# A row table in HBM at a pitch of 1280 B instead of 1032 B

**Trace summary.** One profiled execution on the slowest core, in us unless ns is written; L12 is line 12 of the kernel. 1 busy time (PEld: TensorE's weight loads), 2 busy tenths in 40 slices (PEclk: granted clock), 3 DMA queues, 4 the chain that ended last, 5 costly groups with the idle time before them and its releaser, 6 DMA issues.

```text
span 871.4 us, 10106 instructions
## 1 busy us (share of the span) xinstructions
PE 614.9 (71%) x2587; PEld 459.6 (53%) x2626; DVE 504.7 (58%) x2337; ACT 533.8 (61%) x545; POOL 416.8 (48%) x453
## 2 busy tenths in 40 slices
PE   2637667676358677787787787878777874998665
PEld 2424444444036555666555565655565653776554
DVE  3447867766536365656645674664566563854563
ACT  2658878898856566665656566575666656535500
POOL 6323343431067555654565655445655544545440
PEclk9877987988557788777887777877877776867767
DMA  9999999999999999999999999999999999977421
GB/s 349 427 426 426 426 426 426 425 425 427 426 416 409 411 416 414 412 413 413 401 403 413 403 402 402 389 405 398 394 404 408 404 408 380 364 310 263 144 53 36
DMA packets 61164, 328.89 MB, mean 377 GB/s; under 512 B 10935, under 2 KB 11925, under 8 KB 27312
## 3 DMA queue, kind: packets, MB, share of 16 engines
q1 hardware_dynamic: 38016, 276.84, 77.3%
q0 software_dynamic: 17920, 42.46, 13.5%
q10 hardware_dynamic: 5168, 8.92, 2.8%
HBM read 319.62 MB, written 16.84 MB: 386 GB/s over the span
## 4 chain that ended last, share of the span: by engine, by line
DMA 58%; issue 15%; PE 12%; ACT 5%; DVE 5%; SPq 2%; POOL 2%; DVEq 1%; ACTq 0%; POOLq 0%
DMA adj_sb<-in_adj_dram 53%; PE pT L575 5%; DMA table<-arena 4%; ACT mask L431 4%; PE packed L532 2%; PE pT L582 2%; SPq L295 1%; PE pz L565 1%; POOL rstd L344 1%; PE pz L548 1%; PE pz L557 1%; ACT arena L446 1%; POOL arena L353 1%; DVE vals L704 1%; DVE arena L693 1%
## 5 line engine op out<-in xcount | busy, mean ns | idle before, releaser
L431 ACT ACTIVATE mask<-adj_sb 128x4096 uint8<-128x4096 int32 x128 | 463.2, 3619 | 240.2 <-DMA adj_sb<-in_adj_dram 233.8
L406 POOL DMA_INDIRECT arena<-table,idx x320 | 333.2, 1041 | 280.0 <-DVE idx L753 112.1
L575 PE MATMUL pT<-arena,wts 128*128 128x256 f32 x512 | 189.6, 550 | 0.3 <-DVE wts L805 0.3
L532 PE MATMUL packed<-mask,shifts 128*128 128x512 f16 x512 | 143.8, 412 | 39.7 <-ACT mask L431 37.1
L575 PEld LDWEIGHTS pT<-arena,wts 128*128 128x128 f32 x512 | 146.6, 294 | 32.4 <-issue 0.4
L565 PE MATMUL pz<-wexp,band 128*128 128x12 f32 x256 | 58.0, 361 | 100.4 <-ACT wexp L453 100.4
L805 DVE TENSOR_TENSOR wts<-ident,wexp 128x1024 f32<-128x1024 f32 x32 | 39.3, 1229 | 131.3 <-ACT wexp L453 131.2
L565 PEld LDWEIGHTS pz<-wexp,band 128*128 128x128 f32 x256 | 55.0, 317 | 103.0 <-ACT wexp L453 103.0
L516 PE MATMUL pz<-arena 128*128 128x256 f32 x256 | 76.4, 451 | 29.9 <-DVE arena L679 20.3
L532 PEld LDWEIGHTS packed<-mask,shifts 128*128 128x128 bf16 x512 | 51.6, 106 | 84.4 <-ACT mask L431 28.7
L516 PEld LDWEIGHTS pz<-arena 128*128 128x128 f32 x256 | 55.3, 228 | 42.7 <-DVE arena L679 24.0
(11 more groups left out here) (99 smaller groups left out, 716.0 us busy)
## 6 DMA issues: line engine op xcount, KB each, us to landing
adj_sb<-in_adj_dram SPq DMA_DIRECT2D x256, 1024.0 KB, 15.6
table<-arena POOLq DMA_DIRECT2D x32, 258.0 KB, 6.4
xres<-in_x_dram SPq DMA_DIRECT2D x8, 1024.0 KB, 24.3
out_dram<-ot ACTq DMA_DIRECT2D x32, 256.0 KB, 8.3
arena<-table,idx POOLq DMA_INDIRECT x320, 6.3
arena<-in_L_gnn_W_dram ACTq DMA_DIRECT2D x1, 256.0 KB, 8.2
arena<-in_L_gnn_b_dram ACTq DMA_DIRECT2D x1, 128.0 KB, 11.3
arena<-in_L_gnn_a_dram ACTq DMA_DIRECT2D x1, 128.0 KB, 14.4
```

Of the source, the lines that this page charges most:

```text
L406: pool.indirect_dma_start(out=slots[:, u % 3, s, :], out_offset=None, in_=table[:, :], in_offset=bass.IndirectOffsetOnAxis(ap=idx[:, u % 2 ...
L431: nc.scalar.activation(mask[:, f % MRING, :].rearrange("p (c o) -> p o c", o=2), adj_sb[:, f % RING, :].rearrange("p (o c) -> p o c", o=2) ...
L532: last = nc.tensor.matmul(packed[k % RING][:, :], shifts[:, NJ * i + j, :], words[:, j * BW:(j + 1) * BW], start=False, stop=(i == 1 and j ...
L575: nc.tensor.matmul(acc[u % 2][:, t, :], diag[:, t, s, :], slots[:, u % 3, t * L + s, 0:D], start=(t == 0 and s == 0), stop=False)
```

**Old kernel.**

| what | value |
|---|---|
| time, median of 3 runs | 873.67 us (873.55 to 874.8) |
| profiled execution: its time, its span | 873.15 us, 871.4 us |
| busy: PE, DVE, ACT, POOL | 614.9, 504.7, 533.8, 416.8 us |
| DMA: bytes, mean rate | 328.89 MB, 377 GB/s |
| HBM read, written | 319.62 MB, 16.84 MB |
| granted TensorE clock, mean | 0.779 |

**Computes.**

```python
# x: 8192x256 f32; adj: 8192x8192 int32, about 4 ones in a row; W: 256x256; b: 256; a: 256x1
h   = relu(layernorm(x))
inp = h @ W
t   = tanh(h @ W + b)
e   = (t @ a)[:, 0]                       # one score for each node
mask   = (adj > 0) & (sum(t, axis=1) != 0)[None, :]
scores = where(mask, e[None, :], -1e30)
w   = where(mask, exp(scores - max(scores, axis=1)), 0)
out = x + (w / max(sum(w, axis=1), 1e-30)) @ inp
```

**Change tried.** The table's rows are laid at a pitch of 1280 B (five pieces of 256 B). The table is declared as 40960 pieces of 64 floats; the buffer in SBUF from which rows are stored has the same pitch, and its padding is stored with it. An index counts pieces, so VectorE multiplies by 5; a gather still moves 258 floats (1032 B) from where its index points.

```diff
@@ -41,6 +41,9 @@
     NS = 2 * L + PG
     TW = D + 2
     E = D
+    PIECE = 64
+    PITCH = 5
+    RW = PITCH * PIECE
     LW = K + 2
     POS = 7
     EBIAS, MANT, EXPMASK = 127 + POS, 23, 0x7F800000
@@ -106,14 +109,14 @@
         return 8 * (r // 4 % 2) + 4 * (r // 8) + r % 4
 
 
-    table = nc.dram_tensor("table", (N, TW), f32, kind="Internal").ap()
+    table = nc.dram_tensor("table", (N * PITCH, PIECE), f32, kind="Internal").ap()
     erow = nc.dram_tensor("erow", (N,), f32, kind="Internal").ap()
     x_b = x.rearrange("(n p i) d -> n p i d", p=P, i=BATCH)
     out_p = out.rearrange("(n p j t) d -> n j p t d", p=P, j=BATCH // 2, t=2)
     adj_t = adj.rearrange("(n p i) (h c) -> n i h p c", p=P, i=BATCH, h=4)
-    table_m = table.rearrange("(n p j t) c -> n j p t c", p=P, j=BATCH // 2, t=2)
+    table_m = table.rearrange("(n p j t q) c -> n j p t (q c)", p=P, j=BATCH // 2, t=2, q=PITCH)
     erow_t = erow.rearrange("(n p i) -> p n i", p=P, i=BATCH)
-    table_g = table.rearrange("(g i p) c -> g p i c", p=P, i=GB)
+    table_g = table.rearrange("(g i p q) c -> g p i (q c)", p=P, i=GB, q=PITCH)
 
     with ExitStack() as ctx:
         def sb(name, shape, dt):
@@ -158,11 +161,11 @@
         zb = arena[:, 4 * D:8 * D].rearrange("p (u i d) -> p u i d", u=2, d=D)
         th = arena[:, 8 * D:12 * D].rearrange("p (u i d) -> p u i d", u=2, d=D)
         hT = arena[:, 12 * D:16 * D].rearrange("p (u c) -> p u c", u=2)
-        stage = arena[:, 16 * D:16 * D + 8 * TW].rearrange("p (q i c) -> p q i c", q=4, c=TW)
-        w_sb = arena[:, 16 * D + 8 * TW:18 * D + 8 * TW].rearrange("p (k d) -> p k d", d=D)
-        bias = arena[:, 18 * D + 8 * TW:19 * D + 8 * TW]
-        avec = arena[:, 19 * D + 8 * TW:20 * D + 8 * TW]
-        FILLED = 20 * D + 8 * TW
+        stage = arena[:, 16 * D:16 * D + 8 * RW].rearrange("p (q i c) -> p q i c", q=4, c=RW)
+        w_sb = arena[:, 16 * D + 8 * RW:18 * D + 8 * RW].rearrange("p (k d) -> p k d", d=D)
+        bias = arena[:, 18 * D + 8 * RW:19 * D + 8 * RW]
+        avec = arena[:, 19 * D + 8 * RW:20 * D + 8 * RW]
+        FILLED = 20 * D + 8 * RW
         g_tab = [arena[:, p * GB * TW:(p + 1) * GB * TW].rearrange("p (i c) -> p i c", c=TW) for p in range(2)]
 
         stats = sb("stats", [P, BATCH, 6], f32)
@@ -323,7 +326,7 @@
                     for g in range(NL):
                         if g >= 2:
                             sp.wait_ge(g_mm[1], NQ // 2 * r + g - 1)
-                        sp.dma_start(g_tab[g % 2], table_g[block_at(2 * g) // 2]).then_inc(g_table[g % 2], 16)
+                        sp.dma_start(g_tab[g % 2], table_g[block_at(2 * g) // 2, :, :, 0:TW]).then_inc(g_table[g % 2], 16)
                     sp.wait_ge(g_ot, r + 1)
                     sp.dma_start(out[bass.ds(first, P, step=BATCH), :], ot[:, 0, 0, :]).then_inc(g_out, 16)
                     sp.wait_ge(g_out, 16 * (r + 1))
@@ -333,7 +336,7 @@
         def _(pool):
             nc.gpsimd.memset(ident[:, :], 0.0).then_inc(gconst, 1)
             nc.gpsimd.memset(mhalf[:, :], -0.5).then_inc(gconst, 1)
-            nc.gpsimd.memset(arena[:, 16 * D:16 * D + 8 * TW], 0.0).then_inc(gconst, 1)
+            nc.gpsimd.memset(arena[:, 16 * D:16 * D + 8 * RW], 0.0).then_inc(gconst, 1)
             nc.gpsimd.memset(arena[:, FILLED:], 0.0).then_inc(consts, 1)
             pool.wait_ge(gconst, 3)
             nc.gpsimd.affine_select(out=ident[:, :], in_=ident[:, :], compare_op=ALU.not_equal, fill=1.0,
@@ -398,7 +401,7 @@
                     store_rows(m - 2)
 
             last_row = pool.alloc_register("last_row")
-            pool.reg_mov(last_row, N - 1)
+            pool.reg_mov(last_row, N * PITCH - 1)
             for q in range(4):
                 pool.wait_ge(stored[q], 16 * (NP // 4))
 
@@ -751,7 +754,7 @@
                 v.tensor_scalar(over[:, 2 * u:2 * u + 2], found[:, 2 * u:2 * u + 2], -float(L), 0.0, op0=ALU.add, op1=ALU.max)\
                  .then_inc(over_ready, 1)
                 v.tensor_scalar(idx[:, u % 2, 0:2 * L].rearrange("p (t s) -> p t s", t=2), lists[:, 2 * u:2 * u + 2, 0:L],
-                                -1.0, float(N), op0=ALU.mult, op1=ALU.add).then_inc(idx_rows, 1)
+                                -float(PITCH), float(N * PITCH), op0=ALU.mult, op1=ALU.add).then_inc(idx_rows, 1)
 
             def places(u):
                 dve.wait_ge(end_ready, u + 1)
@@ -775,7 +778,7 @@
                                            in1=found_at[:, g, 0:OV], op0=ALU.is_equal, op1=ALU.mult,
                                            accum_out=ekey[:, g:g + 1])
                 v.drain()
-                v.tensor_scalar(idx[:, u % 2, 2 * L:], ekey[:, :], -1.0, float(N), op0=ALU.mult, op1=ALU.add)\
+                v.tensor_scalar(idx[:, u % 2, 2 * L:], ekey[:, :], -float(PITCH), float(N * PITCH), op0=ALU.mult, op1=ALU.add)\
                  .then_inc(idx_places, 1)
                 for g in range(PG):
                     last = v.tensor_scalar(back[:, u % 2, g, :], number[:, :], whose[:, u % 3, g, 1:2], None, op0=ALU.is_equal)
```

**Predicted.** The prediction took transfers on full DMA queues to bound the kernel where the change acts. 873.7 us plus 4.8 for the stored padding gave about 878.4, less half a microsecond for cheaper rows: 877.9 us, between 869 and 880.

**Effect.** Change in run time: +0.54%.

The changed kernel takes 878.65 us (median of 20 runs, 875.47 to 883.7) against 873.88 us before (20 runs, 871.87 to 878.11). The ratio is 1.0054, with a 95% interval of 1.0037 to 1.007: slower by 4.7 us, between 3.2 and 6.1.

What follows compares the result with a forecast made beforehand.

Steps and rivals of the forecast that it cites:

- 2.03 MB more, stored while the DMA queues are full: Table stores: 8192 rows of 248 B more, in the same 32 issues; 4.8 us at 426 GB/s.
- a stored byte costs what a loaded one does: Second to eleventh slice, about 22 to 240 us: slices with stores move as much as those without, 425 to 427 GB/s.
- the delay goes through to the end: Adjacency loads after the stores: with the queues full, the added bytes delay every later load by 4.8 us.
- gathers gain nothing from rows on multiples of 256 B: Gathers, from 244 us: a 1032 B read touches 17 blocks of 64 B, at most 5 of 256 B, at either pitch.
- the forecast's rival: Between 240 and 720 us, aligned rows give back half of 24 us of transfer time: about 866.5 us; faster had chance 0.25.
- half a microsecond for a chance of cheaper rows: Whole kernel: taken off the sum of about 878.4 us, giving 877.9 us.
- The end of the kernel was left alone: From about 760 us: a chain of TensorE and VectorE work that the change does not touch.

**Why the prediction was right.**

**The cause: 2.03 MB more, stored while the DMA queues are full.** The rows carry 248 B of padding each, 8192 rows of them. At the 426 GB/s that the first stage moves, that is 4.8 us, and 4.7 us were measured. With 2.03 MB of an early load left out, so that the new layout moved the bytes of the old one, the kernel took 873.0 us; with the old layout and 2.03 MB of other writes added it took 878.6 us, as the change does (878.65); with twice the padding (4.13 MB, 9.7 us by the same rate) 883.1 us, which is 9.1 above the kernel before. Bytes make the loss in both layouts, and without them the new layout shows none.

**That a stored byte costs what a loaded one does** was the forecast's first step, taken from slices with stores that move as much as slices without. In fact each of those ten slices, from 22 to 240 us, holds one to four of the 32 stores, so none is without; their rate does not follow the number of stores. A stretch without stores lies ahead of the first one, and it bears the step out: 426 GB/s in the kernel before (the window's length; busy time and count of PE, of PE's weight loads, of DVE, ACT and POOL; granted TensorE clock, DMA share, GB/s).

```profile
22.00:36.60 14.60, 9.76 (x46) 6.50 (x46) 6.02 (x23) 9.16 (x10) 6.03 (x8) 0.87 1.01 426
```

From the first store, at 36.7 us, to the first gather, the kernel before and then the changed one:

```profile
36.70:244.00 207.30, 127.43 (x486) 80.20 (x492) 136.37 (x605) 168.23 (x224) 62.45 (x89) 0.80 1.01 426
```

```profile
36.70:248.50 211.80, 127.47 (x485) 81.00 (x491) 136.48 (x605) 168.39 (x224) 61.98 (x89) 0.81 1.01 426
```

The engines do the same work in both (ScalarE 168.2 and 168.4 us, VectorE 136.4 and 136.5), the queues are full in both (share 1.01) at the same 426 GB/s, and the second stretch is 4.5 us longer. Nothing but transfers grew. The queues of the two stretches (packets, MB, share of 16 engines' time) have the loads that SyncE issues in q1 and the stores in q0; first the kernel before, then the changed one:

```profile
q1 hardware_dynamic: 10936, 79.59, 91.0%
q0 software_dynamic: 2560, 8.46, 10.0%
```

```profile
q1 hardware_dynamic: 10922, 79.50, 89.0%
q0 software_dynamic: 2560, 10.49, 12.0%
```

The loads are the same but for 0.1 MB, and the stores are 2.03 MB more. A MB takes 2.37 us of the 16 engines when it is loaded, in both, and 2.45 and 2.42 us when it is stored.

**That the delay goes through to the end** was the next step: every later adjacency load starts later, the landing of these loads is the largest part of the chain that ended last (53% of the span before, 60% after), and nothing after the first stage has slack to take the delay up. The scans of the adjacency buffers on ScalarE, which wait for these loads, show the delay: from the 37th to the 81st of the 128 scans (231 to 509 us in the kernel before) they start later than in the kernel before by 4.5 us in the median in the changed kernel, by 4.6 us with 1032 B rows and 2.03 MB of other writes, by 9.5 us at 1536 B, and by 1.6 us at 1280 B with 2.03 MB of loads left out. From the first gather to the end of the span, the profiled executions took:

| kernel | first gather | to the end of the span |
|---|---|---|
| before, 1032 B | 244.0 us | 627.4 us |
| changed, 1280 B (an execution of 883.7 us) | 248.5 us | 633.4 us |
| 1280 B, 2.03 MB of loads left out | 245.8 us | 625.3 us |
| 1032 B, 2.03 MB of other writes added | 250.1 us | 627.6 us |
| 1536 B | 253.4 us | 628.1 us |

Four of the five lie within 2.8 us, whatever the pitch and however late they began: the delay is handed on, whole as far as these single executions can tell. The changed kernel's 633.4 us come from its one profiled execution, the longest of its 20 (median 878.65), and the other kernel with the same 1280 B rows does not show them. At the 81st scan that execution is 4.8 us behind the kernel before, at the 97th 10.0 us; why, no run tells.

**That gathers gain nothing from rows on multiples of 256 B** was the point on which a faster kernel hung (a forecast of 866.5 us if aligned rows gave back half of the rate lost while gathers run). It was argued by counting blocks: 1032 B touch as many blocks of 64 B, and at most as many of 256 and 512 B, at either pitch. The traces bear it out. The first 200 us after the first gather, and the 200 us after those, of the kernel before:

```profile
244.00:444.00 200.00, 147.21 (x645) 112.47 (x655) 111.41 (x532) 123.37 (x104) 120.98 (x117) 0.76 1.02 411
444.00:644.00 200.00, 157.53 (x681) 122.98 (x691) 118.96 (x570) 123.02 (x103) 108.18 (x105) 0.77 1.01 402
```

of the changed kernel, at 1280 B:

```profile
248.50:448.50 200.00, 149.77 (x645) 114.62 (x655) 111.70 (x530) 123.36 (x104) 120.52 (x117) 0.76 1.02 411
448.50:648.50 200.00, 152.07 (x658) 118.90 (x669) 114.95 (x549) 119.80 (x101) 105.93 (x104) 0.76 1.01 391
```

at 1280 B with 2.03 MB of loads left out (its stretches begin 1.8 us before its first gather):

```profile
244.00:444.00 200.00, 149.09 (x652) 113.32 (x650) 111.99 (x532) 124.38 (x104) 119.86 (x116) 0.74 1.02 413
444.00:644.00 200.00, 152.44 (x677) 118.69 (x678) 117.58 (x561) 120.97 (x104) 109.05 (x105) 0.76 1.01 398
```

of the kernel with 1032 B and other writes added (its stretches begin 1.6 us before its first gather):

```profile
248.50:448.50 200.00, 145.04 (x653) 110.76 (x654) 111.19 (x529) 122.53 (x104) 120.19 (x117) 0.76 1.02 412
448.50:648.50 200.00, 152.76 (x678) 118.46 (x679) 117.15 (x565) 120.81 (x102) 107.80 (x104) 0.77 1.01 397
```

and at 1536 B, where every row begins on a multiple of 512 B:

```profile
253.50:453.50 200.00, 147.44 (x655) 112.39 (x655) 111.36 (x529) 123.31 (x104) 120.28 (x117) 0.76 1.02 412
453.50:653.50 200.00, 155.23 (x681) 120.17 (x682) 117.61 (x566) 120.99 (x103) 105.19 (x103) 0.77 1.01 398
```

In the first 200 us all five move 411 to 413 GB/s, at 1032, 1280 and 1536 B alike. In the next 200 us four of them move 397 to 402, the pitch of 1032 B with both 402 and 397, and the changed kernel 391: there lies most of what its long execution lost beyond the first stage, against the kernel before 11 GB/s for 200 us, which is 2.2 MB or 5.5 us at 402 GB/s. The fall from 426 GB/s while gathers run therefore isn't the rows' alignment; what makes it was not tried.

The gathers' own transfers say it more directly. Over the 500 us from the first gather on, the software queue carries gathers alone. Its line (packets, MB, share of 16 engines' time) before, changed, at 1280 B with loads left out, at 1032 B with other writes, and at 1536 B:

```profile
q0 software_dynamic: 12948, 28.72, 15.5%
q0 software_dynamic: 12864, 28.53, 15.4%
q0 software_dynamic: 12898, 28.63, 15.2%
q0 software_dynamic: 12937, 28.71, 15.3%
q0 software_dynamic: 12864, 28.53, 15.3%
```

That is 2.70 and 2.66 us of the 16 engines for a MB at 1032 B, 2.70 and 2.65 at 1280 B, and 2.68 at 1536 B: the kernels of one pitch differ as much as the pitches do.

The Trainium skill, "DMA: Bandwidth & Descriptors", section "How a descriptor splits into AXI transactions", says by the vendor's account that a descriptor which does not start on a multiple of 256 B also fetches the bytes from the boundary below it. Rows at 1032 B start 124 B above such a boundary in the mean (the offsets are the multiples of 8 B from 0 to 248); over the 33,000 rows that the 42.46 MB leave after the 8.45 MB of stores that would be 4.1 MB of reads, an estimate of 9.6 us at 426 GB/s saved by the change. The measurement does not agree: the same bytes take 878.6 us in either layout, 9.6 us is more than the intervals leave room for, and the gathers' time for a MB does not fall by the tenth that 124 of 1156 B would be.

How tight this is: the layout's own effect is the difference between the changed kernel (ratio 1.0054, 1.0037 to 1.007) and the old layout with the added writes (ratio 1.0052, 1.0028 to 1.0077), 0.2 us by the ratios, and the two intervals leave room for 3 to 4 us either way. The changed kernel with 2.03 MB of loads left out lies at 0.9979, between 0.9957 and 1.0: a gift of the layout of up to 3.8 us is not excluded by that run; the 12 us that the forecast's rival needed are.

**The sizes.** The forecast was 873.7 + 4.8 = 878.4 us, less half a microsecond for a chance of cheaper rows, so 877.9; without that half microsecond it would have been 0.2 us off the measured 878.65 instead of 0.8, and no run gives a reason for it. That 4.7 and 4.8 us agree to a tenth is partly luck: the interval is 3.2 to 6.1 us. The end of the kernel was left alone, as forecast: after the adjacency has come, the same chain of TensorE and VectorE work follows, only later.

**What to carry to other kernels.**

Where transfers fill the queues, padding that is stored is paid for by its bytes at the rate of that stretch, and the delay reaches the end when the chain behind is made mostly of transfers too. Before padding rows for alignment, compare the rate of the stretch in which the rows are read at both pitches, and move the same bytes elsewhere in a trial: the two together tell what the layout gives and what the bytes take. When one profiled execution is longer than the median, split it at an event that both kernels have, such as the first gather, and believe only the part that other kernels with the same feature show again.

**What was not expected.**

The forecast gave alignment one chance in four of making the kernel faster and took half a microsecond off for it; no gain showed, up to rows on multiples of 512 B (the stretch of 200 us behind the first gather moves 411 to 413 GB/s at every pitch). Not foreseen at all was that the next 200 us differ by some per cent between executions: 391 GB/s in the one of the changed kernel, 398 in the one of the kernel with the same rows and 2.03 MB of loads left out.
